# First attention without row sums on ScalarE, divided after the values; GpSimd rounds fp8 weight chunks; first patch in front

### What does this kernel compute?

```python
x = x + tanh(g_xattn[0]) * L0_xattn(layernorm(x), ctx, mask)   # 4 patches of 128, 8 heads of 8
x = x + tanh(g_ffn[0])   * L0_ffn(layernorm(x))                # fp8
x = x + tanh(g_xattn[1]) * L1_xattn(layernorm(x), ctx)         # 32 heads of 16, 8 key heads
x = x + tanh(g_ffn[1])   * L1_ffn(layernorm(x))                # 8 experts of rank 16

def L0_xattn(qk, v, masks):      # for each patch of 128 columns
    scores = einsum('bhdi,bhdj->bhij', Wq @ qk + bq, Wk @ qk + bk) / sqrt(8)
    attn = softmax(where(masks > 0, scores, -1e9), axis=-1)
    o = gelu(einsum('bhij,bhdj->bhdi', attn, Wv @ v + bv))
    return (Wo @ o + bo) * masks

def quantize_fp8(x, scale):
    return clip(x / scale, -448, 448).astype(float8_e4m3fn)
def L0_ffn(x, w):
    out = (quantize_fp8(x, s_in) * s_in) @ (quantize_fp8(w, s_w) * s_w).T
    return quantize_fp8(out, s_out) * s_out
```

### What was edited?

In the first attention the exponentials are taken without row sums. Two columns of ones beside the values of each group of heads give the sums in the product with the values. The output of each patch (128 x 128) is copied to SBUF, transposed, divided by its sums on VectorE, and transposed back as 64 rows, on which gelu and projection now work. GpSimd multiplies no blocks there; it scales, rounds and clips weight chunks 0 to 2 whole, and scales chunk 3. VectorE takes both steps of chunk 3 after the attention and before y0. All block copies of the first attention go to VectorE. Queries and keys are made for the first patch first and then for the other three, the mask's product stands ahead of that of the keys, ScalarE makes all queries, and products that don't belong to the first attention move behind it. The two row layouts of the weights in front of and behind the gelu shrink to 64 rows.

```diff
+SIZE_MAX = 2.0 ** 126
...
                 if n < BANKS:
                     w = b // GROUPS
                     pe.wait_ge(S["k0"], w + 1)
-                    pe.wait_ge(S["q0_first"], w // 2 + 1)
-                    pe.wait_ge(S["q0_second"], w // 2 + 1)
+                    pe.wait_ge(S["q0"], min(w, 1) + 1)
...
             def transposes(n):
-                pe.wait_ge(S["norm"], n + 1)
+                if n < BANKS:
+                    pe.wait_ge(S["probs"], n + 1)
+                else:
+                    pe.wait_ge(S["norm"], n - BANKS + 1)
...
+                pe.wait_ge(S["probt"], n + 1)
                 pair = b // 2
                 if n < BANKS:
-                    out = O[:, pair * P:(pair + 1) * P]
+                    if n == 0:
+                        pe.wait_ge(S["k0"], WIN)
+                        pe.wait_ge(S["v0"], 1)
+                    if n == 2:
+                        pe.wait_ge(S["v0"], 1)
+                    out = O0[pair % 2]
+                    if b % 2 == 0 and pair >= 2:
+                        pe.wait_ge(S["on0"], pair - 1)
                 else:
...
+            def out0_flip(w):
+
+                if w < WIN - 1:
+                    pe.wait_ge(S["oraw"], w + 1)
+                else:
+                    pe.wait_ge(S["oraw_dve"], 1)
+                pe.transpose(O0T[w % 2], oraw[:, w, :], ident).then_inc(S["o0t_mm"], 1)
+
+            def out0_back(w):
+
+                pe.wait_ge(S["on0"], w + 1)
+                pe.transpose(ON0T[0:E0, w * P:(w + 1) * P], on0[:, w, :], ident).then_inc(S["on0t_mm"], 1)
...
-            warm(13, SC[0])
-
+            warm(12, SC[0])
+
+            pe.wait_ge(S["mrow"], 1)
+            pe.wait_ge(S["erow"], 2)
+            mask0_mm(0)
+            mask0_mm(1)
             pe.wait_ge(LD["w0"], 16)
             pe.wait_ge(S["xln0"], 1)
-            pe.wait_ge(S["mrow"], 1)
-            pe.wait_ge(S["erow"], 1)
             keys0_mm(0)
             queries0_mm(0)
+            pe.wait_ge(S["xln0"], 2)
             keys0_mm(1)
             score_pair(0)
             queries0_mm(1)
             score_pair(2)
...
-            pe.wait_ge(LD["ctxn"], 16)
-            pe.wait_ge(S["k0"], 2)
-            for w in range(WIN):
-                last = mm(V0P[:, w * E0:(w + 1) * E0], ctxn[:, w * P:(w + 1) * P], w0[:, WV0:WV0 + E0],
-                          start=True, stop=True)
-            last.then_inc(S["v0_mm"], 1)
             for n in range(BANKS):
-                if n % 2 == 0 and n + S_LEAD < BANKS:
-                    score_pair(n + S_LEAD)
                 if n == BANKS - 1:
                     last_transposes(n)
                 else:
                     transposes(n)
-                if n == 2:
-
-                    pe.wait_ge(LD["wkv1"], 16)
-                    pe.wait_ge(LD["ctxt"], 16)
-                    pe.wait_ge(S["v0"], 1)
-                    for c in range(NCH):
-                        mm(KV1[:, 0:P], wkv1[:, c, 0:P], ctxt[:, c, :], start=c == 0, stop=c == NCH - 1)
+                if n == 0:
+                    pe.wait_ge(LD["ctxn"], 16)
+                    pe.wait_ge(S["k0"], 1)
+                    for w in range(WIN):
+                        last = mm(V0P[:, w * E0:(w + 1) * E0], ctxn[:, w * P:(w + 1) * P], w0[:, WV0:WV0 + E0],
+                                  start=True, stop=True)
+                    last.then_inc(S["v0_mm"], 1)
+                if n % 2 == 0 and n + S_LEAD < BANKS:
+                    score_pair(n + S_LEAD)
+                if n == 4 or n == 6:
+                    out0_flip(n // 2 - 2)
                 if n > 0:
                     values(n - 1)
             values(BANKS - 1)
-
-            for c in range(NCH):
-                last = mm(KV1[:, P:2 * P], ctxt[:, c, :], wkv1[:, c, P:], start=c == 0, stop=c == NCH - 1)
-            last.then_inc(S["kv1_mm"], 1)
...
+            out0_flip(WIN - 2)
+            for w in range(WIN - 2):
+                out0_back(w)
+            out0_flip(WIN - 1)
+            out0_back(WIN - 2)
+            pe.wait_ge(LD["wkv1"], 16)
+            pe.wait_ge(LD["ctxt"], 16)
+            keys1_mm(0)
+            out0_back(WIN - 1)
+            for c in range(1, NCH):
+                keys1_mm(c)
             pe.wait_ge(S["gelu"], 1)
             pe.wait_ge(LD["wo0"], 16)
             for h in range(2):
                 mm(Y[h][:, 0:HALF], wo0[:, :], g0[:, h * HALF:(h + 1) * HALF], start=True, stop=True)\
                     .then_inc(S["y_mm"], 1)
-
-
-            pe.wait_ge(S["zeroed"], 4)
+            for c in range(NCH):
+                last = mm(KV1[:, P:2 * P], ctxt[:, c, :], wkv1[:, c, P:], start=c == 0, stop=c == NCH - 1)
+            last.then_inc(S["kv1_mm"], 1)
+
...
+                    out, src = prob[:, n % P_BUFS, h, :], SC[n % S_BANKS][:, h * P:(h + 1) * P]
+                    if n < BANKS:
+                        last = act.activation(out, src, ACT.Exp, bias=nmax[:, n, h:h + 1])
+                    else:
+                        last = act.activation(out, src, ACT.Exp, bias=nmax[:, n, h:h + 1],
+                                              accum_out=psum_[:, n - BANKS, h:h + 1])
                     if n % BANKS == BANKS - 1 and h == BH // 2 - 1:
                         last.then_inc(S["probs_half"], 1)
                 last.then_inc(S["probs"], 1)
...
+            queries0(0)
+            queries0(1)
...
             act.wait_ge(S["v0_mm"], 1)
             vals = V0P[:, 0:WIN * E0].rearrange("p (w g h d) -> p w g h d", w=WIN, g=GROUPS, h=GH)
             for g in range(GROUPS):
                 last = act.activation(v0[:, :, g, :, g * DH0:(g + 1) * DH0], vals[:, :, g, :, :], ACT.Copy)
             last.then_inc(S["v0"], 1)
+            weight_size(0)
             for n in range(2, BANKS):
                 probs(n)
-                if n in (2, 4, 6):
-                    weight_size(n // 2)
-                if n - 2 in ACT_COPIES:
-                    probt_copy(n - 2)
-            act.wait_ge(S["pv"], BANKS)
-            act.activation(g0[:, :], O[:, :], ACT.Gelu, bias=cst[:, BV:BV + 1]).then_inc(S["gelu"], 1)
+                if n in (2, 4, 5):
+                    weight_size(n // 2 if n < 5 else NCH - 1)
+                if n % 2 == 1:
+                    out0_copy(n // 2 - 1)
+            act.activation(spare[:, :], halfm[:, :], ACT.Gelu)
+            act.wait_ge(S["on0t_mm"], WIN)
+            act.activation(g0[:, :], ON0T[0:E0, :], ACT.Gelu, bias=cst[0:E0, BV:BV + 1]).then_inc(S["gelu"], 1)
...
+
+            def out0_scale(w):
+                dve.wait_ge(S["o0t_mm"], w + 1)
+                heads = O0T[w % 2].rearrange("p (h c) -> p h c", h=GH)
+                dve.reciprocal(rec0[:, w, :].rearrange("p (h g) -> p h g", h=GH),
+                               heads[:, :, HEAD_ROWS:HEAD_ROWS + GROUPS]).then_inc(S["rec0"], 1)
+                dve.wait_ge(S["rec0"], w + 1)
+                dve.tensor_tensor(on0[:, w, :].rearrange("p (h g d) -> p h g d", h=GH, g=GROUPS),
+                                  heads[:, :, 0:HEAD_ROWS].rearrange("p h (g d) -> p h g d", g=GROUPS),
+                                  rec0[:, w, :].rearrange("p (h g) -> p h g", h=GH).unsqueeze(3)
+                                  .to_broadcast([P, GH, GROUPS, DH0]), ALU.mult).then_inc(S["on0"], 1)
...
-            def weight_step(c, second):
-
-                if second:
-                    dve.wait_ge(S["wt"], c + 1)
-                    dve.scalar_tensor_tensor(out=wu[:, c, :], in0=wa[:, c, :], scalar=FP8_FLOOR, in1=wt[:, c, :],
-                                             op0=ALU.max, op1=ALU.subtract).then_inc(S["wu"], 1)
-                else:
-                    dve.wait_ge(S["ws"], c + 1)
-                    dve.wait_ge(S["wa"], c + 1)
-                    dve.scalar_tensor_tensor(out=wt[:, c, :], in0=wa[:, c, :], scalar=FP8_FLOOR, in1=ws[:, c, :],
-                                             op0=ALU.max, op1=ALU.subtract).then_inc(S["wt"], 1)
+            def weight_round(c):
+
+                dve.wait_ge(S["ws"], c + 1)
+                dve.wait_ge(S["wa"], c + 1)
+                dve.scalar_tensor_tensor(out=wt[:, c, :], in0=wa[:, c, :], scalar=FP8_FLOOR, in1=ws[:, c, :],
+                                         op0=ALU.max, op1=ALU.subtract).then_inc(S["wt"], 1)
+                dve.wait_ge(S["wt"], c + 1)
+                dve.scalar_tensor_tensor(out=wu[:, c, :], in0=wa[:, c, :], scalar=FP8_FLOOR, in1=wt[:, c, :],
+                                         op0=ALU.max, op1=ALU.subtract).then_inc(S["wu_dve"], 1)
...
-            normalise(0, xln0[:, :], x[:, :], rs[:, 0:1], "xln0")
+            normalise(0, xln0[:, 0:P], x[:, 0:P], rs[:, 0:1], "xln0")
+            normalise(0, xln0[:, P:], x[:, P:], rs[:, 0:1], "xln0")
+            keys0(0)
             for k in range(3):
                 dve.reciprocal(inv[:, k:k + 1], cst[:, S_IN + k:S_IN + k + 1]).then_inc(S["inv"], 1)
             dve.wait_ge(S["inv"], 3)
```

(223 more changed lines are left out.)

28 lines of the change are left out of this document (11 added, 17 removed).

### What does the profiler show before the change?

How to read it: one execution, slowest core, us unless ns; L and a number is a source line. 1 busy time by engine, 2 the same in 40 slices (tenths; PEclk the granted TensorE clock), 3 DMA queues, 4 the chain that set the end, 5 groups by cost and what they waited for, 6 DMA issues and landing times.

```text
span 73.7 us, 1338 instructions; the slowest of 8 cores (73.0 to 73.7 us)
## 1 busy us (share of the span) xinstructions
PE 62.2 (84%) x430; PEld 37.1 (50%) x430; DVE 52.0 (71%) x127; ACT 42.3 (57%) x173; POOL 29.8 (40%) x38
## 2 busy tenths in 40 slices
PE   5999797398998578999499899999799998998450
PEld 2334465374765336643175289776465553446120
DVE  0079977977999489999949973656899884064440
ACT  0610249999989995983339321399999910112300
POOL 6230049999455799507100020006959730002000
PEclk9999999965899999999999999999999999999999
DMA  0958899999830000000000000000000000000004
GB/s 8 273 69 203 288 371 406 316 348 330 308 118 0 0 4 0 0 0 0 0 9 0 0 0 0 0 0 0 0 0 9 4 0 0 0 0 0 0 0 142
DMA packets 2312, 5.91 MB, mean 80 GB/s; under 512 B 385, under 2 KB 897, under 8 KB 2050
## 3 DMA queue, kind: packets, MB, share of 16 engines
q1 hardware_dynamic: 2016, 5.69, 24.4%
q10 hardware_dynamic: 290, 0.15, 0.7%
HBM read 5.57 MB, written 0.26 MB: 79 GB/s over the span
## 4 chain that ended last, share of the span: by engine, by line
PE 34%; DVE 21%; ACT 17%; DMA 12%; issue 7%; POOL 3%; SPq 1%; DVEq 1%; ACTq 0%
DMA wf<-in_wf 12%; ACT prob L445 11%; PE SC L218 7%; PE SC L305 5%; PE PT L235 4%; PE O L289 3%; ACT wa L468 3%; PE O L270 2%; DVE bn L557 2%; POOL rs L821 2%; DVE nmax L613 2%; DVE probt L624 2%; PE PT L427 2%; DVE wt L635 2%; PE A L270 2%
## 5 line engine op out<-in xcount | busy, mean ns | idle before, releaser
L445 ACT ACTIVATE prob<-SC,nmax 128x128 f32<-128x128 f32 x64 | 22.8, 422 | 2.8 <-DVE nmax L613 2.8
L826 POOL TENSOR_TENSOR prob<-prob,prec 128x512 f32<-128x512 f32 x14 | 14.7, 1059 | 10.8 <-DVE prec L618 10.8
L445 ACT ACTIVATION_READ_ACCUMULATOR prob<-SC,nmax 128x1 f32 x64 | 16.6, 263 | 0.0
L613 DVE TENSOR_REDUCE nmax<-SC 128x4 f32<-128x512 f32 x16 | 10.7, 678 | 2.7 <-PE SC L218 2.6
L821 POOL TENSOR_TENSOR rs<-ve,halfm 128x1 f32<-128x1 f32 x4 | 2.4, 604 | 20.0 <-DVE ve L561 20.0
L235 PE MATMUL PT<-w,prob 128*128 128x128 f32 x56 | 9.6, 300 | 0.9 <-POOL prob L826 0.7
L235 PEld LDWEIGHTS PT<-w,prob 128*128 128x128 f32 x56 | 6.5, 148 | 4.6 <-POOL prob L826 2.8
L843 POOL TENSOR_SCALAR ws<-wf,inv 128x512 f32<-128x512 f32 x4 | 6.5, 1633 | 4.8 <-DMA wf<-in_wf 4.8
L624 DVE COPY probt<-PT 128x512 f32<-128x512 f32 x11 | 7.4, 677 | 0.4 <-PE PT L235 0.2
L193 PE MATMUL SC<-warm_src 128*128 128x512 bf16 x20 | 6.9, 505 | 0.9 <-POOL warm_src L850 0.9
L218 PE MATMUL SC<-k,q 64*128 64x256 f32 x32 | 5.0, 436 | 2.3 <-ACT prob L445 1.8
(11 more groups left out here) (150 smaller groups left out, 105.9 us busy)
## 6 DMA issues: line engine op xcount, KB each, us to landing
wf<-in_wf SPq DMA_DIRECT2D x2, 512.0 KB, 9.1
wq<-in_wq SPq DMA_DIRECT2D x1, 1024.0 KB, 10.8
wo<-in_wo SPq DMA_DIRECT2D x1, 1024.0 KB, 12.6
wkv<-in_wkv SPq DMA_DIRECT2D x1, 512.0 KB, 10.5
wlow<-in_wlow SPq DMA_DIRECT2D x1, 272.0 KB, 12.6
x<-in_x SPq DMA_DIRECT2D x1, 256.0 KB, 2.8
ctxn<-in_ctxn SPq DMA_DIRECT2D x1, 256.0 KB, 9.1
ctxt<-in_ctxt SPq DMA_DIRECT2D x1, 256.0 KB, 10.7
```

What stands on the lines that cost most here:

```text
L445: last = act.activation(prob[:, n % P_BUFS, h, :], SC[n % S_BANKS][:, h * P:(h + 1) * P], ACT.Exp, bias=nmax[:, n, h:h + 1], accum_out=psu ...
L613: dve.tensor_reduce(nmax[:, n, :], SC[n % S_BANKS][:, :].rearrange("p (h j) -> p h j", h=BH), AX_X, ALU.max, negate=True).then_inc(S["nmax ...
L826: pool.tensor_tensor(at, at, prec[:, n, :].unsqueeze(2).to_broadcast([P, BH, P]), ALU.mult)\
```

### How long did it take before?

| what | value |
|---|---|
| time, median of 3 runs | 76.84 us (76.03 to 77.19) |
| time of the profiled execution | 75.56 us |
| its span, slowest core | 73.7 us (cores 73.0 to 73.7) |
| granted clock by core | 0.975 to 1.0 |
| PE busy | 62.2 us (84%) |
| DVE busy | 52.0 us (71%) |
| ACT busy | 42.3 us (57%) |
| POOL busy | 29.8 us (40%) |

### Did it help?

The edit saved 0.56% of the run time.

The changed kernel takes 75.33 us (median of 10 runs, 75.17 to 75.51), the kernel before, measured beside it ten times, 75.90 us. The ratio is 0.9944, 95% interval 0.9925 to 0.9963: 0.6% faster, about 0.4 us. On a second chip the unedited changed kernel took 75.35 us, the kernel before 75.67, ratio 0.9970 (0.9953 to 0.9987). Some executions, most of all of the kernel before, are slower by some per cent, with a lower granted clock on some cores; the medians include them and the ratios leave them out.

A forecast was written before the change was run, and what follows sets the result against it. The prediction took y0's start as deciding, held by GpSimd's three chunks, chunk 3's scaling (ending 28.2) and two VectorE steps of 0.68: y0 at about 29.6, 0.9 us earlier, so 76.84 - 0.9 is about 75.9 us, between 74.3 and 79.0.

The forecast's parts named there:

- The start of y0 decides: Behind y0, which started at 30.54 us before, hardly anything changes, so its start on VectorE sets the gain.
- GpSimd takes back most of the gain: GpSimd's three whole weight chunks delay y0 to about 29.6 us, though the attention would allow 28 to 29 us.
- Priced like the clip, in the two-operation form, scaling and floor take 0.9 us, the subtractions 1.08: GpSimd's weight work: scaling and floor 0.9 us each, two subtractions 1.08 each, clip 0.88; with issue about 4.9 a chunk.
- The strongest way to the slower side, the scaling at its old price: 78.2 us: One-input GpSimd passes at 1.63 us: 80.8 us; only the scaling so: 78.2. Chance of over 2% slower: 0.29.
- The chain starts at 13.5: GpSimd's chunk work starts at about 13.5 us, behind the values product ending at 12.5, two copies and 0.75 on ScalarE.
- The gelu 1.5 to 2.5 us earlier: End of the first attention: without row-sum reads and seven 1.08 us block products, its gelu starts 1.5 to 2.5 us earlier.

### Why was the prediction right, and the step of it that failed?

The change made the kernel 0.6% faster (ratio 0.9944, interval 0.9925 to 0.9963; 75.90 to 75.33 us) where 75.9 us from 76.84, a gain of 0.9 us, was forecast. The direction and the small size were right, the gain about half of the forecast. That the figure 75.9 is also what the kernel before took in ten runs is chance: 76.84 was the median of three. **The main cause of so small a gain: the addition of the output bias (y0) stands on VectorE behind the rounding of the last weight chunk, and that waits for GpSimd, which after the change works off three chunks from 14.38 to 28.02 us (4.77 us for a whole one) and then scales the fourth; y0 starts at 30.09 us on the slowest core, 0.45 us earlier than before.** The attention, itself only 0.6 us shorter, follows close behind: VectorE is done with it 0.48 us before GpSimd's last scaling, and TensorE, which runs on from the gelu through other products, 0.31 us before the rounded activations that come from y0.

- *The start of y0 decides.* Right for the changed kernel, with little to spare. Behind y0 its chain of waits has the same steps as before, and with the scaling put back in its old form y0 started 2.6 us later and the time rose by 3.0 us. But y0 decides only as long as TensorE's way from the gelu is shorter, and it is by 0.3 us. With all four scalings moved in front of the first rounding y0 came 0.6 us earlier and the time fell by 0.2 us only; on all eight cores the chain of waits then ran from the gelu along TensorE, past y0. The prediction has no such path.
- *GpSimd takes back most of the gain.* Right, and shown: with TensorE's order changed so that the attention ended 1.7 us earlier, and seven more idle products to keep TensorE from idling, the kernel took 75.32 us against 75.35 of the changed kernel on the same chip.
- *Priced like the clip, in the two-operation form, scaling and floor take 0.9 us, the subtractions 1.08.* The sum came out nearly right (4.77 us a chunk, 4.9 forecast) by luck, through errors that cancel: scaling 0.69, floor 0.61 and clip 0.61 us (forecast 0.9, 0.9 and 0.88) were cheaper; the two subtractions with 1.27 us each were dearer than the product with a broadcast factor whose price of 1.08 they had been given, and the time between the operations was longer. The GPSIMD Engine Reference of the Trainium skill, section "Performance versus the Vector engine", gives two-input operations about 2.6 cycles an element, bound by the read port, and its best loop about 1.8. At the 1.2 GHz used there that is an estimate of 1.11 and 0.77 us for 512 elements. The order agrees with this trace, the sizes don't (1.27 us for two inputs, 0.61 to 0.69 for one), and the measured ones hold here. The product with a broadcast factor, still used in the second attention of the same kernel, takes 1.04 us.
- *The strongest way to the slower side, the scaling at its old price: 78.2 us.* Not what happened, but a true rival: with only the second multiplication by 1.0 taken away the scaling took 1.56 us and the kernel 78.31 us in its one execution, against 76.36 us of the kernel before on the same chip. The form of one instruction decides whether this change gains or loses.
- *The chain starts at 13.5.* The first magnitude was done and rounding began at 14.38. The product for the values was put at 11.42, as before; it began at 12.14, since it now stands behind the transposes of block 0 (from 11.65) on TensorE. These 0.9 us, less 0.16 saved over the three chunks and 0.2 on the last scaling, are why y0 came at 30.09 and not at 29.6.
- *The gelu 1.5 to 2.5 us earlier.* **This step failed: it was 0.6 us earlier on the slowest core (28.54 to 27.94), 0.4 by the medians of the eight cores (28.02 to 27.65).** The work did shrink, but the price was taken from what was removed, without following the order on each engine. TensorE has the product of block 1's values behind the scores of blocks 6 and 7, which wait for the exponentials of block 3; ScalarE's copy of the first output waits for that product and stood idle for 1.6 us. With these two exchanged on TensorE the gelu came 1.8 us earlier still (25.86, by the medians), 2.2 us earlier than before the change, which is what had been forecast. The gain had been in the work and was lost in the order.

That both chains bound the kernel is seen when each is relieved alone and then both, against the changed kernel: all scalings in GpSimd's idle time in front of the first rounding -0.2 us; the exchange on TensorE alone +0.9 us, most of it from a fall of TensorE's clock; both together -1.8 us (73.52 us). These three ran on a chip on which the unedited changed kernel did not; by their ratios to the kernel before it is -0.6, +0.4 and -2.2 us, with the same outcome. Had GpSimd alone held the kernel back, the first edit would have given over 1 us; had the attention alone, the second would have given all.

### What carries over to other kernels?

Where two chains end close together, relieve each alone and then both: single edits that give next to nothing can be worth 2% together. Look at the chain of waits of each such run anew, on all cores, for the place where the chains meet can be another than the one assumed, here TensorE's transposes and not only y0. Price the shorter work by following the instruction that each engine waits for next, not by the busy time removed, and when work moves to an idle engine, put what needs no late input (here the scalings) into the wait in front of its first dependent step. When the work in front of a wait gets shorter, look at TensorE's clock behind it.

### What did the runs show of the hardware?

- A GpSimd multiplication of 128 x 512 f32 by a per-partition factor took 1.56 to 1.63 us with one operation and 0.69 us with a second one, a multiplication by 1.0. That it depends on the form is shown by the kernel that differed in nothing else (1.56 against 0.69 us); why, no run here shows.
- With the exchange on TensorE alone, TensorE did its 8 idle products, stood idle from 34.1 to 35.5 us (1.44 us on each core), and was then granted 0.50 to 0.71 of its clock in the two stretches of 2 us from 36 to 40 us on four of eight cores (mostly the lower level of 1.2 GHz, each stretch being a mean), and 1.0 on the others. The four cores ended about 0.8 us later. Seven more idle products of about 0.24 us filled the gap and kept 1.0 everywhere in these stretches. TensorE: Matmul & The Clock Gate of the Trainium skill, section "What's actually happening", says that the throttled state is the default and that activity releases it; the trace agrees in that the clock fell after idleness, and adds that the same gap cost the clock on some cores and not on others.
- VectorE's rounding steps (two SBUF inputs) took 0.90 to 1.17 us on average before, beside a working GpSimd, and 0.69 us after, with GpSimd idle. The one that began at 29.93 us, just before a GpSimd clip at 30.09, took 0.68 us, and that clip 0.99 us instead of the 0.61 us of the changed kernel. SBUF — State Buffer of the Trainium skill, section "Who interferes with whom", says that a VectorE instruction with two SBUF inputs contends with a GpSimd instruction that reads SBUF; these numbers agree.
